# Half of the attention probabilities' transposes on VectorE and DMA in place of TensorE; six score banks and one transpose bank

**Profiler page.** How to read it: one execution, slowest core, us unless ns; L and a number is a source line. 1 busy time by engine, 2 the same in 40 slices (tenths; PEclk the granted TensorE clock), 3 DMA queues, 4 the chain that set the end, 5 groups by cost and what they waited for, 6 DMA issues and landing times. The chain is left out here.

```text
span 1221.1 us, 24102 instructions
## 1 busy us (share of the span) xinstructions
PE 1156.9 (95%) x7354; PEld 908.9 (74%) x7354; DVE 853.8 (70%) x1957; ACT 740.7 (61%) x1920; POOL 589.0 (48%) x511
## 2 busy tenths in 40 slices
PE   4859999999999999999999999999999999599997
PEld 4737777777777777777777777777777776387886
DVE  3878676767676767777776767777767685476654
ACT  2636676767676767676666666666667665254221
POOL 2446474747475657575657565665656540100000
PEclk8779999999999999999999999999999999799999
DMA  9220010101010000000000101010101010740001
GB/s 266 75 72 1 2 35 0 35 0 34 4 31 17 17 17 17 17 17 17 17 22 13 35 0 35 0 35 0 35 0 35 0 35 1 224 155 1 18 18 35
DMA packets 23163, 42.39 MB, mean 35 GB/s; under 512 B 5920, under 2 KB 15776, under 8 KB 20704
## 3 DMA queue, kind: packets, MB, share of 16 engines
q1 hardware_dynamic: 22496, 39.16, 12.0%
q0 software_dynamic: 640, 2.88, 0.9%
HBM read 31.42 MB, written 10.62 MB: 34 GB/s over the span
## 5 line engine op out<-in xcount | busy, mean ns | idle before, releaser
L991 ACT ACTIVATE prob<-scores,nm 128x512 f32<-128x512 f32 (+3 forms) x640 | 394.3, 622 | 98.1 <-DVE nm L918 84.3
L915 DVE TENSOR_REDUCE mx<-scores 128x1 f32<-128x512 f32 (+1 forms) x576 | 348.9, 619 | 72.7 <-PE scores L854 62.4
L877 PE MATMUL work<-ident,prob 128*128 128x128 f32 x2176 | 325.9, 275 | 1.0 <-ACT pt L1007 0.7
L877 PEld LDWEIGHTS work<-ident,prob 128*128 128x128 f32 x2176 | 261.2, 141 | 74.4 <-issue 32.8
L927 DVE COPY pt<-work 128x384 f32<-128x384 f32 (+2 forms) x320 | 193.7, 605 | 141.5 <-PE work L877 140.9
L852 PE MATMUL scores<-k_hi,q_hi 128*128 128x512 f32 (+3 forms) x640 | 269.2, 421 | 8.8 <-DVE q_lo L797 7.9
L865 PE MATMUL work<-pt,vals 128*64 128x256 f32 (+3 forms) x2016 | 268.8, 401 | 0.9 <-DVE pt L927 0.9
L854 PE MATMUL scores<-k_hi,q_lo 128*128 128x512 f32 (+3 forms) x640 | 232.7, 364 | 0.0
L853 PE MATMUL scores<-k_lo,q_hi 128*128 128x512 f32 (+3 forms) x640 | 231.4, 361 | 0.0
L785 POOL TENSOR_TENSOR yc<-y,cosr 64x512 f32<-64x512 f32 x60 | 76.9, 1281 | 308.3 <-ACT y L1016 308.3
L865 PEld LDWEIGHTS work<-pt,vals 128*64 128x64 f32 x2016 | 142.3, 137 | 109.1 <-issue 64.3
(11 more groups left out here) (199 smaller groups left out, 1255.5 us busy)
## 6 DMA issues: line engine op xcount, KB each, us to landing
cosr<-rl_scratch SPq DMA_DIRECT2D x16, 512.0 KB, 4.7
ot_scratch<-sinr SPq DMA_DIRECT2D x16, 512.0 KB, 4.2
ot<-ot_scratch SPq DMA_DIRECT2D x16, 512.0 KB, 10.3
xs<-in_L_attn_x_dram SPq DMA_DIRECT2D x4, 512.0 KB, 15.1
xn<-in_L_attn_W_o_dram SPq DMA_DIRECT2D x1, 2048.0 KB, 9.4
x<-in_L_attn_x_dram SPq DMA_DIRECT2D x1, 2048.0 KB, 12.4
out_dram<-res SPq DMA_DIRECT2D x4, 512.0 KB, 2.9
z<-in_L_attn_W_dq_nope_dram POOLq DMA_DIRECT2D x1, 1024.0 KB, 7.4
```

The lines of the kernel that those rows point to most:

```text
L877: ins = pe.transpose(wbank[BANK[("t", v)]][:, k * P:(k + 1) * P], prob[:, v % SBANKS, k * P:(k + 1) * P], ident[:, :])
L915: dve.tensor_reduce(mx[:, i, k:k + 1], b, AX_X, ALU.max).then_inc(unit_max, 1)
L991: act.activation(prob[:, v % SBANKS, 0:n], sbank[v % SBANKS][:, 0:n], ACT.Exp, bias=nm[:, i:i + 1], accum_out=lsum[:, i, k:k + 1]).then_in ...
```

**Timings so far.**

| what | value |
|---|---|
| time, median of 3 runs | 1223.04 us (1222.35 to 1223.68) |
| the profiled execution: time, span | 1222.91 us, 1221.1 us |
| PE busy | 1156.9 us (95%) |
| PE weight loads busy (beside PE) | 908.9 us (74%) |
| DVE busy | 853.8 us (70%) |
| ACT busy | 740.7 us (61%) |
| POOL busy | 589.0 us (48%) |
| DMA | 42.39 MB in 23163 packets, 35 GB/s |
| TensorE clock granted, mean | 0.975 of full speed |

**Computes.**

```python
h = _layernorm(x) * (1 + ca) + sa
norm_q = rmsnorm(h @ W_cq, q_scale);  norm_kv = rmsnorm(h @ W_ckv, kv_scale)
q_nope, q_rope = norm_q @ W_dq_nope, apply_rope(norm_q @ W_dq_rope)      # 16 heads, 128 + 64
k_nope, value  = norm_kv @ W_dk_nope, norm_kv @ W_dv                     # 16 heads, 128 each
k_rope = apply_rope(h @ W_krope) / NH                                    # one for all heads
scores = einsum('bhqd,bhkd->bhqk', query, key) * scale                   # S = 2048
scores = where(causal, scores, -1e9)
attn = softmax(scores, axis=-1)
out = einsum('bhqk,bhkd->bhqd', attn, value) @ W_o
x = x + ga * out                                                         # then the feed-forward part
```

**Change tried.** The first 4 or 8 key blocks of the tiles of groups 1 to 5 (`SETS`), 18 of a head's 40 units, each 512 keys wide, are no longer transposed by TensorE. VectorE transposes the sixteen 32x32 blocks of each 32-row band inside their band and writes them to `blocked`; 16 DMAs for each set then carry the bands to the partitions where the transpose has them, in `pt`, and `values` waits for the landing and reads them through a strided pattern. The other 22 units are turned as before, into one work bank in place of two, and 15 of them are copied by ScalarE and 7 by VectorE. Scores have six banks, in rounds of 5, 5, 6, 6, 6, 6, 6 units. The leads, the places of the values and the projections, the order of SP's DMAs and the halves in which values are summed are set anew, and some scratch tiles share one allocation. The rest of the diff is the bookkeeping that follows from this.

```diff
 FIRST = [sum(UNITS[:i]) for i in range(NT)]
 NU = sum(UNITS)
 TILE_OF = [i for i in range(NT) for _ in range(UNITS[i])]
-SBANKS = 5
-WBANKS = 3
-LEAD_S = {1: [6], 2: [7, 4], 3: [5, 6, 6], 4: [6, 6, 6, 7]}
-LEAD_M = {1: [5], 2: [6, 6], 3: [5, 6, 5], 4: [6, 6, 6, 5]}
-LEAD_E = {1: [3], 2: [4, 2], 3: [1, 3, 3], 4: [3, 4, 2, 4]}
-MAXIMA_LAST = {3: [1], 4: [1, 3]}
-assert NU % SBANKS == 0
...
-START = 6
-QP_AFTER = {9: 0, 18: 1, 25: 2, 38: 3}
+ROUNDS = [5, 5, 6, 6, 6, 6, 6]
+SBANKS = max(ROUNDS)
+TBANKS = 7 - SBANKS
+SBANK = [b for r in ROUNDS for b in range(r)]
+LEAD_S = {1: [7], 2: [7, 3], 3: [5, 6, 6], 4: [5, 6, 7, 8]}
+LEAD_M = {1: [5], 2: [5, 5], 3: [5, 3, 6], 4: [5, 6, 2, 5]}
+LEAD_E = {1: [4], 2: [4, 1], 3: [1, 3, 3], 4: [3, 3, 3, 2]}
+MAXIMA_LAST = {3: [1], 4: [0, 1], 1: [], 2: [0]}
+assert len(SBANK) == NU
+def same_bank_before(v):
+    return next(w for w in range(v - 1, v - 3 * SBANKS, -1) if SBANK[w % NU] == SBANK[v % NU])
+START = 9
+QP_AFTER = {11: 0, 21: 1, 29: 2, 37: 3}
 DVE_CHUNKS = 2
 GROUPS = [(0, 4), (4, 3), (7, 3), (10, 2), (12, 2), (14, 2)]
 NG = len(GROUPS)
-PV_BEFORE = {7: 0, 13: 1, 23: 2, 30: 3, 35: 4, 41: 5}
-LOW_AT = {7: 0, 13: 1, 23: 2, 30: 3, 35: 4, 41: 5}
-TAKE_AT = {7: 0, 12: 1, 23: 2, 30: 3, 35: 4, 41: 5}
+PV_BEFORE = {10: 0, 19: 1, 26: 2, 31: 3, 39: 4, 46: 5}
+LOW_AT = {10: 0, 19: 1, 26: 2, 31: 3, 39: 4, 46: 5}
+TAKE_AT = {10: 0, 19: 1, 26: 2, 35: 3, 40: 4, 46: 5}
+SETS = {1: 4, 2: 4, 3: 8, 4: 8, 5: 8}
+SLOTS = 2
+LANDING = 16 * 16
+STORE_BEHIND = 1
+ACT_MOVES = [1, 2, 3, 4, 5, 7, 9, 10, 11, 12, 14, 16, 17, 19, 20]
 PT_COLS = [max((t + n) * n for t, n in GROUPS[b::2]) * P for b in range(2)]
...
 def blocks_of(i):
-    each, more = divmod(i + 1, UNITS[i])
-    return [each + (k < more) for k in range(UNITS[i])]
+    shared = SETS.get(group_of_tile(i), 0)
+    whole = shared // TPC
+    each, more = divmod(i + 1 - shared, UNITS[i] - whole)
+    return [TPC] * whole + [each + (k < more) for k in range(UNITS[i] - whole)]
...
+def by_dma(v):
+    return BLOCK0[v % NU] < SETS.get(group_of(v) % NG, 0)
...
+def first_in_set(v):
+    return by_dma(v) and v % NU == FIRST[GROUPS[group_of(v) % NG][0]]
...
+NDMA = shuffles(NU - 1)
+NTURN = turns(NU - 1)
+SET_UNITS = {n: [v for v in range(NU) if by_dma(v) and group_of(v) == n] for n in SETS}
+SLOT = {n: k % SLOTS for k, n in enumerate(SETS)}
+SET_COLS = max(SETS[n] * GROUPS[n][1] * P for n in SETS)
...
+def set_before(n):
+    same = [m for m in SETS if SLOT[m] == SLOT[n]]
+    return same[same.index(n) - 1]
...
+def by_act(v):
+    return (turns(v) - 1) % NTURN in ACT_MOVES
...
-BANK = {use: n % (WBANKS - 1) for n, use in enumerate(TURNED)} | {use: WBANKS - 1 for use in OTHERS}
-BEFORE = {use: TURNED[n - WBANKS + 1] for n, use in enumerate(TURNED) if n >= WBANKS - 1}
+BANK = {use: n % TBANKS for n, use in enumerate(TURNED)} | {use: TBANKS for use in OTHERS}
+BEFORE = {use: TURNED[n - TBANKS] for n, use in enumerate(TURNED) if n >= TBANKS}
...
+        zero = sb("zero", [P, 1])
+        zeros = zero[:, 0:1].to_broadcast([P, CH])
         rb, on = cosr[0:KVR, :], sinr[0:KVR, :]
-        oraw = sb("oraw", [KVR, S])
-        tmp = sb("tmp", [KVR, CH])
+        ocols = sb("ocols", [P, S])
+        oraw = ocols[0:KVR, :]
+        tmp, yc, ys = ocols[KVR:P, 0:CH], ocols[:, CH:2 * CH], ocols[:, 2 * CH:3 * CH]
         prob = sb("prob", [P, SBANKS, CH])
         pt = [sb(f"pt{b}", [P, PT_COLS[b]]) for b in range(2)]
         parked = sb("parked", [P, NC + 1, CH])
+        blocked = sb("blocked", [P, SLOTS, SET_COLS])
         mx = sb("mx", [P, NT, 4])
         nm = sb("nm", [P, NT])
         l = sb("l", [P, NT])
...
             t, k = GROUPS[n]
             return pt[n % 2][:, 0:(t + k) * k * P].rearrange("p (j q) -> p j q", q=k * P)
+        def shuffle_slot(n):
+            k = GROUPS[n][1]
+            return blocked[:, SLOT[n], 0:SETS[n] * k * P].rearrange("p (j b r q) -> p j b r q", b=TPC, r=k, q=P // TPC)
+        def regrouped(n):
+            k = GROUPS[n][1]
+            return probs(n)[:, 0:SETS[n], :].rearrange("p j (b x) -> p j b x", b=TPC)
...
-                if v >= SBANKS:
-                    pe.wait_ge(exp_done, after(h, NU, v - SBANKS + 1))
-                b, k0 = sbank[u % SBANKS], BLOCK0[u] * P
+                if same_bank_before(v) >= 0:
+                    pe.wait_ge(exp_done, after(h, NU, same_bank_before(v) + 1))
+                b, k0 = sbank[SBANK[u]], BLOCK0[u] * P
...
-                last = group_units(n)[1]
+                full, tiles = GROUPS[n]
                 bank_free(h, ("o", n), at_end)
-                wait_moved(pe, h, last - 1)
-                wait_moved(pe, h, last)
-                full, tiles = GROUPS[n]
-                for j in range(full + tiles):
+                for act in (True, False):
+                    wait_moved(pe, h, group_moves(n, act)[-1])
+                if n in SETS:
+                    pe.wait_ge(landed[n], after(h, LANDING, LANDING))
+                half = halves(n)
+                first, stop = [half.index(a) for a in range(2)], [full + tiles - 1 - half[::-1].index(a) for a in range(2)]
+                for j, a in enumerate(half):
                     q0 = max(0, j - full) * P
-                    ins = pe.matmul(outputs(n)[j % 2 * KVR:(j % 2 + 1) * KVR, q0:tiles * P], vals[:, j, :],
-                                    probs(n)[:, j, q0:tiles * P], start=(j < 2), stop=(j >= full + tiles - 2))
+                    src = probs(n)[:, j, q0:tiles * P]
+                    if j < SETS.get(n, 0):
+                        src = src.rearrange("p (b r q) -> p r b q", b=TPC, r=tiles)
+                    ins = pe.matmul(outputs(n)[a * KVR:(a + 1) * KVR, q0:tiles * P], vals[:, j, :], src,
+                                    start=(j in first), stop=(j in stop))
                 ins.then_inc(pv_done, 1)
             def step(h, v, last=False):
@@ -871,12 +964,13 @@
                     values(h, PV_BEFORE[v], last)
                 if last and v >= NU:
                     return
-                pe.wait_ge(exp_done, after(h, NU, v + 1))
-                bank_free(h, ("t", v), last)
-                for k in range(width(v) // P):
-                    ins = pe.transpose(wbank[BANK[("t", v)]][:, k * P:(k + 1) * P],
-                                       prob[:, v % SBANKS, k * P:(k + 1) * P], ident[:, :])
-                ins.then_inc(turned, 1)
+                if not by_dma(v):
+                    pe.wait_ge(exp_done, after(h, NU, v + 1))
+                    bank_free(h, ("t", v), last)
+                    for k in range(width(v) // P):
+                        ins = pe.transpose(wbank[BANK[("t", v)]][:, k * P:(k + 1) * P],
+                                           prob[:, SBANK[v % NU], k * P:(k + 1) * P], ident[:, :])
+                    ins.then_inc(turned, 1)
...
-            def move_odd(h, v):
-                if v % 2 == 0:
-                    return
-                dve.wait_ge(turned, after(h, NU, v + 1))
-                if first_in_group(v):
-                    dve.wait_ge(pv_done, after(h, NG, group_of(v) + 1))
-                dve.tensor_copy(transposed(v), turned_bank(v)).then_inc(odd_moved, 1)
+            def move(h, v):
+                if by_dma(v):
+                    n, n_h = group_of(v) % NG, v // NU
+                    if first_in_set(v) and set_before(n) < n:
+                        dve.wait_ge(landed[set_before(n)], after(h, LANDING, LANDING * (n_h + 1)))
+                    elif first_in_set(v) and n_h:
+                        dve.wait_ge(landed[set_before(n)], after(h, LANDING, LANDING * n_h))
+                    dve.wait_ge(exp_done, after(h, NU, v + 1))
+                    j0, i = BLOCK0[v % NU], TILE_OF[v % NU]
+                    dve.transpose(shuffle_slot(n)[:, j0:j0 + TPC, :, i - GROUPS[n][0], :].rearrange("p j b q -> p (j b) q"),
+                                  prob[:, SBANK[v % NU], :].rearrange("p (b q) -> p b q", q=P // TPC)).then_inc(shuffled, 1)
+                elif not by_act(v):
+                    dve.wait_ge(turned, after(h, NTURN, turns(v)))
+                    if first_move(v):
+                        dve.wait_ge(pv_done, after(h, NG, group_of(v) + 1))
+                    dve.tensor_copy(transposed(v), turned_bank(v)).then_inc(dve_moved, 1)
...
+                w = same_bank_before(v)
+                if w >= 0:
+                    if by_dma(w):
+                        act.wait_ge(shuffled, after(h, NDMA, shuffles(w)))
+                    else:
+                        act.wait_ge(turned, after(h, NTURN, turns(w)))
...
+            def regroup(h, n):
+                sp.wait_ge(shuffled, after(h, NDMA, shuffles(SET_UNITS[n][-1])))
+                sp.sem_inc(sp_steps, 1)
+                sp.wait_ge(pv_done, after(h, NG, n + 1))
+                sp.sem_inc(sp_steps, 1)
+                to, src = regrouped(n), shuffle_slot(n)
+                for b in range(TPC):
+                    for a in range(TPC):
```

(140 more changed lines are left out.)

**Outcome.** The kernel now needs 8.0% more time.

| | before | after |
|---|---|---|
| time, median | 1223.36 us (4 runs) | 1320.68 us (4 runs, 1319.02 to 1325.1) |
| ratio of after to before | | 1.080 (95% interval 1.0775 to 1.083) |
| span of the profiled execution | 1221.1 us | 1318.6 us |
| one head (store to store) | 59.0 us | 65.0 us |
| granted TensorE clock, mean | 0.975 | 0.936 |

A forecast was written before the change was run, and what follows sets the result against it. PE was taken to bound the heads: 10.8 us freed in each of 16 gives 173 us, to 1050 us; with 3 us a head of new idle time, 123 us less, so 1100 us, 1065 to 1170 us in 8 of 10.

The forecast's parts named there:

- TensorE alone bounds the heads: In the attention heads PE alone sets the pace: busy all 116.00 us of the stretch 480:596, against 83.94 for DVE.
- Seventy-two transposes free 10.8 us a head: Of a head's 136 128x128 transposes 72 leave PE, at 150 ns each, leaving PE 47.9 us of work.
- Eighty issues cost 34 us and are off TensorE's path while they fit into the head: On SP's queue, 80 more DMAs a head at 1.70 us for four cost 34 us, off PE's path.
- the head of 50.9 us that was forecast: One attention head after the change, 3 us of new idle time on PE included, in place of 58.7 us.
- The way to slower that the prediction named: At 0.78 us an issue SP needs 67 us a head with normalizers, ending near 1355 us; chance of slower 0.12.
- Three microseconds a head of other idle time: New idle time on PE, 3 us a head, from one shared bank, DVE 95% busy and five sets to land.
- One shuffle: A VectorE transpose of 128x512, 18 a head, estimated at 0.6 us each; DVE's work rises from 42.5 to 45.5 us.
- forecast 7.8 us less: Saving per attention head, times 15.7 heads: 123 us less for the kernel, so 1100 us.

**Why the prediction was wrong.**

**The main cause of the slowdown: the SP queue's issues.** The change adds 80 DMAs a head to SP's queue, and each occupies it for 0.65 us with the step to the next. With its other DMAs SP has 58.4 us of work of its own in a 65.0 us head, and waits 5.6 us more for VectorE's shuffles, 1.7 of them for one that stood behind the landing of a set that SP had issued late. TensorE and VectorE wait for what the DMAs carry (100.6 and 74.8 us in all). With half the issues for the same bytes and pieces the kernel took 1181.9 us in place of 1320.7, faster than before the change; with all the issues and half the bytes it took 1307.7 us. The number of issues set the time, not what they moved: the DMA engines were busy at a share of 0.40. Whether a third slot for the sets, or a part of the issues on another engine's queue, would have done as well was not tested.

Point by point:

- *TensorE alone bounds the heads* was right of the kernel before, and it is why the change could have paid.
- *Seventy-two transposes free 10.8 us a head* was too large. The prediction divided the group's busy time by its count, 150 ns. That counts the end of each run of transposes, in which the next matmul is already streaming. From start to start they cost 97 ns, and doing all 2,176 twice added 230 us, 106 ns each. So 7.0 us a head were to be had, 112 us in all in place of 173. The Trainium skill, "TensorE: Matmul & The Clock Gate", section "Single matmul latency", gives the latency of a single bf16 matmul as its streaming time and a constant of 166 to 183 ns. These transposes are of f32, but the trace is in keeping with it: their mean is 275 ns and they start about 97 ns apart, which leaves 178 ns. As the profile models where a matmul ends, this is no test of it.
- *Eighty issues cost 34 us and are off TensorE's path while they fit into the head*: the step that failed. The size was taken from four small stores at 0.425 us each; an issue of the sets took 0.60 us and 0.04 us to the next, so that the 80 alone need 52 us, more than the head of 50.9 us that was forecast, and SP's own work is 58.4 us. And fitting was judged by the sum over the head, where each set must also be through before its reader comes: four sets are due one behind the other, and the queue was ahead of VectorE only once in that row, for 1.7 us. The way to slower that the prediction named, with 0.78 us an issue, was the right mechanism with a chance put too low. That its time, 1355 us, came within 35 us is in part luck: its issue was too dear, and it left out the 6.5 us a head in which SP waits.
- *Three microseconds a head of other idle time*: with half the issues the queue held nobody up and the head took 56.3 us, 4.3 above TensorE's 52.0 us of work (59.0 less 7.0). Of these, VectorE's shuffles account for 1.8 us, shown by making them small: with no set carried after the first head, the kernel took 1188.2 us with whole shuffles and 1162.7 us with small ones. One shuffle took 0.70 us, not 0.6, and VectorE has 47.4 us of work in that head, not 45.5. The rest is open. One transpose bank costs little here, 0.7 us a head in direct waits for its copies, though with three sets in place of five, and so 29 units through the bank in place of 22, TensorE waited 7.1 us a head for them and the kernel took 1381.5 us; other settings changed in that run too, so it does not price the bank alone.
- *The clock* had no term. In the stretch of 5 us in which TensorE stood idle for 2.85 us the granted clock was 0.69, in the next 0.63, after 1.00 before, and 20 value matmuls took 5.66 us, against 3.23 us in the kernel with half the issues at 1.00.

The account of a head: forecast 7.8 us less, measured 6.0 us more, 13.8 us apart. The queue explains 8.7 us (65.0 less 56.3): by the pages of the two kernels 6.2 us of waits for landings and 2.4 us by which the value matmuls, under the lower clock, are busy longer. The transposes explain 3.8 us, and the other idle time 1.3 us.

**What to carry to other kernels.**

Price a matmul that is to be taken away by the distance from its start to the next start, not by the busy time of its group: short runs of small matmuls look half again as dear as they are. Count DMA issues as work of the queue that issues them, here 0.6 to 0.7 us each whether they carry 64 or 512 pieces, and lay them out in time: SP's queue, busy for 90% of the loop, kept its readers waiting in every head. Merge transfers before shrinking them. And check one bank between two engines by the longest row of units that goes through it, not by the average; this last is a guess from one run with eight units in a row, not shown.

**What was not expected of the hardware.**

- The issue of a DMA costs SP about the same, 0.59 to 0.65 us, over a range of 64 to 512 pieces. An exception comes in every head in which a set follows the store of 512 KB at once: the second DMA behind the store took 1.59 us. The Trainium skill, "DMA: Bandwidth & Descriptors", section "Anatomy of one DMA — SWDGE (gpsimd) path", puts the sequencer's dispatch at some 50 ns and the generation of descriptors at "small, variable"; that is another path than this queue's, and no row here splits the 0.6 us.
- Pieces of 256 to 384 bytes from SBUF to SBUF were no burden: 4.7 MB a head moved beside all else with no change of the head (56.3 us with them, in 40 issues, 56.4 us without).
- A stop of TensorE of 2.85 us went with some 7 us at the lower clock level (an estimate from 0.69 and 0.63 over two stretches of 5 us, if both are mixtures of full and half speed), while waits of 1.41 and 1.24 us in the same head lie in stretches of 5 us at 1.00, and so do all the waits of under 1 us in the kernel with half the issues.
